# Output weights turned and split in the attention program, and the first unit's norms on VectorE

**Profile.** One profiled execution on the slowest core, in us unless ns is written; L12 is line 12 of the kernel. 1 busy time (PEld: TensorE's weight loads), 2 busy tenths in 40 slices (PEclk: granted clock), 3 DMA queues, 4 the chain that ended last, 5 costly groups with the idle time before them and its releaser, 6 DMA issues. The chain is left out here.

```text
span 1285.7 us, 28719 instructions
## 1 busy us (share of the span) xinstructions
PE 1226.4 (95%) x9690; PEld 813.7 (63%) x9690; DVE 993.7 (77%) x2048; ACT 966.1 (75%) x2066; POOL 828.4 (64%) x1652
## 2 busy tenths in 40 slices
PE   4799999999999999999999999999999689999997
PEld 4456666666666666666666666666665377788886
DVE  3678788887888787888788887887778876677776
ACT  4677787777877787877787778877787377788886
POOL 1666677767767776767677768766675177344443
PEclk8899999999999999999999999999999789999999
DMA  6000000000000000000000000000000200555452
GB/s 160 2 1 2 2 2 1 2 1 2 2 2 1 1 2 1 2 1 2 1 2 1 2 2 1 2 2 2 2 1 2 68 1 16 118 100 109 99 108 44
DMA packets 36609, 27.98 MB, mean 22 GB/s; under 512 B 8832, under 2 KB 34688, under 8 KB 36480
## 3 DMA queue, kind: packets, MB, share of 16 engines
q1 hardware_dynamic: 35296, 25.92, 9.0%
q10 hardware_dynamic: 1184, 0.40, 0.1%
HBM read 24.09 MB, written 2.23 MB: 20 GB/s over the span
## 5 line engine op out<-in xcount | busy, mean ns | idle before, releaser
L911 ACT ACTIVATE probs<-bank,neg_max 128x512 f32<-128x512 f32 x512 | 347.3, 683 | 212.2 <-DVE neg_max L1051 211.4
L1051 DVE TENSOR_REDUCE neg_max<-bank 128x1 f32<-128x512 f32 x512 | 329.6, 686 | 138.9 <-PE bank L701 137.0
L745 PE MATMUL bank<-probsT,qkv 128*64 128x512 f32 x1024 | 275.1, 617 | 0.3 <-DVE probsT L1211 0.3
L701 PE MATMUL bank<-operands 64*128 64x512 f32 x1536 | 247.4, 426 | 2.8 <-ACT probs L911 2.3
L721 PEld LDWEIGHTS T<-ident,probs 64*128 64x128 f32 x4080 | 167.6, 138 | 46.8 <-issue 20.9
L671 PEld LDWEIGHTS bank<-operands,hT_h 128*128 128x128 f32 x254 | 47.8, 188 | 198.6 <-issue 196.0
L721 PE MATMUL T<-ident,probs 64*128 64x64 f32 x4080 | 170.8, 223 | 2.8 <-issue 1.4
L701 PEld LDWEIGHTS bank<-operands 64*128 64x128 f32 x1536 | 124.7, 185 | 64.0 <-issue 42.3
L1255 POOL TENSOR_TENSOR sq<-qkv 128x256 f32<-128x256 f32 x252 | 150.1, 614 | 15.6 <-ACT qkv L890 15.6
L1057 DVE COPY probsT<-T 128x1024 f32<-128x1024 f32 x128 | 155.6, 1216 | 0.1
L1877 POOL TENSOR_TENSOR hid_l<-act_out,hid_h 128x512 fp32r<-128x512 f32 x64 | 82.8, 1294 | 104.7 <-ACT hid_h L1776 104.7
(11 more groups left out here) (263 smaller groups left out, 2359.3 us busy)
## 6 DMA issues: line engine op xcount, KB each, us to landing
probsT<-gate_scratch SPq DMA_DIRECT2D x64, 256.0 KB, 4.7
out<-x_all SPq DMA_DIRECT2D x8, 256.0 KB, 4.6
probsT<-in_L_ffn_fc_w SPq DMA_DIRECT2D x1, 1024.0 KB, 8.8
raw<-in_L_attn_Wq SPq DMA_DIRECT2D x1, 512.0 KB, 4.6
raw<-in_L_attn_Wk SPq DMA_DIRECT2D x1, 512.0 KB, 7.7
raw<-in_L_attn_Wv SPq DMA_DIRECT2D x1, 512.0 KB, 8.9
raw_o<-in_L_attn_Wo SPq DMA_DIRECT2D x1, 512.0 KB, 8.6
route<-in_L_ffn_sh_w SPq DMA_DIRECT2D x2, 256.0 KB, 5.7
```

The costliest lines, as they stand in the source:

```text
L701: last = nc.tensor.matmul(s_bank(hp, 2 * pair + head)[:], own[rows, q, toks], own[rows, k], start=((q, k) == (QH, KH)), stop=(q == QL))
L745: last = nc.tensor.matmul(O_BANK[rows, :], qkv[:, hp % 4, j, cols], probsT[:, hp % 2, head, j], start=(j == 0), stop=(j == NT - 1), skip_g ...
L911: nc.scalar.activation(probs[:, i % 4], s_bank(hp, i)[:], ACT.Exp, bias=neg_max[:, i:i + 1], accum_out=row_sum[:, hp % 2, i:i + 1]).then_i ...
L1051: nc.vector.reduce_max(neg_max[:, i:i + 1], s_bank(hp, i)[:], AX.X, negate=True).then_inc(max_done, 1)
```

**Old kernel.**

| what | value |
|---|---|
| median of 3 runs | 1292.74 us (1290.89 to 1293.46) |
| profiled execution, its own time | 1287.54 us |
| its span, first to last instruction | 1285.7 us |
| TensorE busy, share of the span | 1226.4 us, 95% |
| VectorE | 993.7 us, 77% |
| ScalarE | 966.1 us, 75% |
| GpSimd | 828.4 us, 64% |
| mean granted TensorE clock | 0.983 |

**Reference program.**

```python
mod = (silu(c) @ wmod)                      # six vectors per batch: sa, ca, ga, sb, cb, gb
h = layernorm(x) * (1 + ca) + sa
q, k, v = (h @ W.T, split in 16 heads of 64, for W in (Wq, Wk, Wv))
q = q / max(norm(q), 1e-12) * q_scale       # over the 64 of a head
k = k / max(norm(k), 1e-12) * k_scale
o = softmax(q @ k.T * 64 ** -0.5) @ v
x = x + ga * (o @ Wo.T + bo)
```

**Change tried.** The transposes of Wo, the copy of its high part and the subtraction of its low part leave the first program. In the attention program TensorE transposes Wo after the eight front projections, into the front banks 3 and 4 (`T2`); ScalarE copies the high part ahead of `high_q(0, 0)`, and VectorE subtracts the low part ahead of `low_q(0, 0)`. The raw weights are loaded into `h2_all`, which is written much later, by the same DMA in the same place of the queue. The matmuls of the modulation vectors write bank 6 and no longer wait for a subtraction. For unit 0, VectorE sums the squares tile by tile (4 sums of 128 x 256 in place of one of 128 x 1024), does the three Newton steps in nine operations (GpSimd's form has twelve) and both multiplications; GpSimd waits for them before the squares of unit 1. All later units are as before. The first transposes of `probs` also wait for the low part of Wo.

```diff
+            raw_o = h2_all[:, 0:H * DH]
+            def wo_half(part, half):
+                return part[:].rearrange("p h c -> p (h c)")[:, half * 512:(half + 1) * 512]
...
-                        sp.dma_start(raw_o[:], Wo).then_inc(s_w[3], 16)
+                        sp.dma_start(raw_o, Wo).then_inc(wo_in, 16)
...
                     def _(pe):
                         pe.wait_ge(s_ident, 2)
-                        for n in range(4):
+                        for n in range(3):
                             pe.wait_ge(s_w[n], 16)
...
                         pe.wait_ge(s_silu, 3)
-                        pe.wait_ge(s_wl, 1)
                         for v in range(6):
-                            last = nc.tensor.matmul(bank[0][:, v * B:(v + 1) * B], wmod_sb[:, v * C:(v + 1) * C],
+                            last = nc.tensor.matmul(bank[6][:, v * B:(v + 1) * B], wmod_sb[:, v * C:(v + 1) * C],
                                                     siluT[:], start=True, stop=True)
...
                     def _(act):
-                        for j in range(8):
+                        for j in range(6):
                             act.wait_ge(s_wt, j + 1)
...
                     def _(dve):
-                        for j in range(8):
+                        for j in range(6):
                             dve.wait_ge(s_wh, j + 1)
...
+            WO_FRONT = 3
+            WO_BANKS = FRONT_BANKS[WO_FRONT:WO_FRONT + WO_HALVES]
+            def norm_parts(hp, part):
+                rows = qkv[:, hp % 4, :, part * P:(part + 1) * P].rearrange("p t (n d) -> p t n d", d=DH)
+                scale = rn[:].rearrange("p (t n) -> p t n", n=4)[:, :, 2 * part:2 * part + 2]
+                return rows, scale.unsqueeze(3).to_broadcast([P, NT, 2, DH])
...
                     def transpose_probs(u, pair):
                         pe.wait_ge(p_done, S_TILES * u + 2 * pair + 2)
+                        if u == 0 and pair == 0:
+                            pe.wait_ge(wo_low, WO_HALVES)
...
+                    def transpose_wo():
+                        pe.wait_ge(wo_in, 16)
+                        pe.wait_ge(pj_copied, WO_FRONT + WO_HALVES)
+                        for half in range(WO_HALVES):
+                            for r in range(4):
+                                chunk = 4 * half + r
+                                last = nc.tensor.transpose(WO_BANKS[half][:, r * P:(r + 1) * P],
+                                                           raw_o[:, chunk * P:(chunk + 1) * P], ident[:])
+                            last.then_inc(wo_turned, 1)
...
                             project(w, w, 0, t, front=NT * w + t)
+                    transpose_wo()
                     transpose_q(0, 0, (h1_done, 1))
                     transpose_k(0, 0)
...
+                    for half in range(WO_HALVES):
+                        act.wait_ge(wo_turned, half + 1)
+                        nc.scalar.activation(wo_half(wo_h, half), WO_BANKS[half][:], ACT.Copy).then_inc(wo_high, 1)
                     high_q(0, 0)
                     high_k(0, 0)
...
+                    def normalise_first():
+                        dve.wait_ge(rn_guess, 1)
+                        for _ in range(3):
+                            link(dve, nc.vector.tensor_tensor(rn_t[:], rn[:], rn[:], ALU.mult))
+                            link(dve, nc.vector.tensor_tensor(rn_t[:], rn_t[:], ss_half[:], ALU.mult))
+                            link(dve, nc.vector.scalar_tensor_tensor(out=rn[:], in0=rn_t[:], scalar=1.5, in1=rn[:],
+                                                                     op0=ALU.add, op1=ALU.mult))
+                        for part in range(2):
+                            rows, by = norm_parts(0, part)
+                            nc.vector.tensor_tensor(rows, rows, by, ALU.mult).then_inc(qn_done, 1)
...
                     for t in range(NT):
                         split_h1(0, t)
-                    sum_squares(0)
+                    for t in range(NT):
+                        dve.wait_ge(sq_done, t + 1)
+                        last = nc.vector.reduce_sum(ss[:, 4 * t:4 * (t + 1)],
+                                                    sq[:, t].rearrange("p (n d) -> p n d", d=DH), AX.X)
+                    last.then_inc(ss_done, 1)
                     guess_norms(0)
+                    normalise_first()
+                    for half in range(WO_HALVES):
+                        dve.wait_ge(wo_high, half + 1)
+                        nc.vector.tensor_tensor(wo_half(wo_l, half), WO_BANKS[half][:],
+                                                wo_half(wo_h, half).bitcast(F32), ALU.subtract).then_inc(wo_low, 1)
                     low_q(0, 0)
                     low_k(0, 0)
...
-                    normalise_qk(0, 0)
+                    pool.wait_ge(qn_done, 2)
                     for t in range(NT):
                         square_projection(1, 1, t)
```

More of the change, by code:

```diff
@@ L319, in adaln_attention_moe @@
             x_in = sem("x_in")
+            wo_in = sem("wo_in")
+            wo_turned = sem("wo_turned")
+            wo_high = sem("wo_high")
+            wo_low = sem("wo_low")
+            WO_HALVES = 2
+            raw_o = h2_all[:, 0:H * DH]
+            def wo_half(part, half):
+                return part[:].rearrange("p h c -> p (h c)")[:, half * 512:(half + 1) * 512]
             def tile_of(b, t):
@@ L365, in adaln_attention_moe @@
                 raw = sb("raw", [P, 3, HP, C])
-                raw_o = sb("raw_o", [P, H * DH])
                 wmod_sb = sb("wmod_sb", [P, 6 * C])
@@ L376, in adaln_attention_moe @@
                 qs_col = sb("qs_col", [P, HP])
-                s_w = [sem(f"s_w{i}") for i in range(4)]
+                s_w = [sem(f"s_w{i}") for i in range(3)]
                 s_mod_in = sem("s_mod_in")
@@ L382, in adaln_attention_moe @@
                 s_wh = sem("s_wh")
-                s_wl = sem("s_wl")
                 s_exp = sem("s_exp")
@@ L435, in _, with weight_part @@
                                 for r in range(4):
-                                    chunk = 4 * half + r
-                                    src = raw[:, n, chunk] if n < 3 else raw_o[:, chunk * P:(chunk + 1) * P]
-                                    last = nc.tensor.transpose(bank[2 * n + half][:, r * P:(r + 1) * P], src, ident[:])
+                                    last = nc.tensor.transpose(bank[2 * n + half][:, r * P:(r + 1) * P],
+                                                               raw[:, n, 4 * half + r], ident[:])
                                 last.then_inc(s_wt, 1)
                         pe.wait_ge(s_silu, 3)
-                        pe.wait_ge(s_wl, 1)
                         for v in range(6):
-                            last = nc.tensor.matmul(bank[0][:, v * B:(v + 1) * B], wmod_sb[:, v * C:(v + 1) * C],
+                            last = nc.tensor.matmul(bank[6][:, v * B:(v + 1) * B], wmod_sb[:, v * C:(v + 1) * C],
                                                     siluT[:], start=True, stop=True)
                         last.then_inc(s_mod, 1)
[L448 to L451, removed]
+                    def weight_part(part, j):
+                        return part[:, j // 2, j % 2 * 512:(j % 2 + 1) * 512]
                     @block.scalar
@@ L458, in _ @@
                         nc.scalar.activation(eT[:], cT[:], ACT.Exp, scale=-1.0).then_inc(s_exp, 1)
-                        for j in range(8):
+                        for j in range(6):
                             act.wait_ge(s_wt, j + 1)
[L461 to L465, removed]
+                            nc.scalar.activation(weight_part(wqkv_h, j), bank[j][:], ACT.Copy).then_inc(s_wh, 1)
+                        act.wait_ge(x0_in, 16)
+                        ln_rows(act, 0, 0)
                     @block.vector
@@ L480, in _ @@
                         guess_std(dve, 0)
-                        for j in range(8):
+                        for j in range(6):
                             dve.wait_ge(s_wh, j + 1)
-                            nc.vector.tensor_tensor(weight_part((wqkv_l, wo_l), j // 2, j % 2), bank[j][:],
-                                                    weight_part((wqkv_h, wo_h), j // 2, j % 2).bitcast(F32),
-                                                    ALU.subtract).then_inc(s_wl, 1)
+                            nc.vector.tensor_tensor(weight_part(wqkv_l, j), bank[j][:],
+                                                    weight_part(wqkv_h, j).bitcast(F32), ALU.subtract)
                         dve.wait_ge(s_small, 9 * 16)
@@ L490, in _ @@
                         dve.wait_ge(s_mod, 1)
-                        nc.vector.tensor_copy(mod_sb[:], bank[0][:, 0:6 * B]).then_inc(s_mc, 1)
+                        nc.vector.tensor_copy(mod_sb[:], bank[6][:, 0:6 * B]).then_inc(s_mc, 1)
                         dve.wait_ge(s_mc, 1)
@@ L1258, in normalise_qk @@
                         pool.wait_ge(rn_guess, w + 1)
```

(9 more changed lines are left out.)

**Estimate beforehand.** The prediction took a chain of single steps in the first 39 us, with no engine full, as the bound; 1.4 + 2.85 - 0.1 + 0.5 = 4.65 us, from 1292.74 to 1288.1 us, 8 in 10 between 1286.0 and 1290.4.

**Outcome.** Run time stayed within half a per cent, down by 0.35%.

The changed kernel took 1286.54 us (median of 10 runs, 1282.36 to 1289.08), beside 1292.55 us for the kernel before (10 runs, 1289.86 to 1294.10). The ratio on record is 0.9965, with a 95% interval of 0.9952 to 0.9977: faster by 4.5 us, with an interval of 3.0 to 6.2. The two medians lie 6.0 us apart, near the upper end of it.

The account below looks back on a forecast made before the run.

Parts of the forecast that it names:

- the gain from the clock: Between 34 and 39 us: a shorter, part-filled gap may keep TensorE's higher clock level; 0.5 us gained, 1.5 at most.
- The first program: End of first program: without the output weights' last subtractions, scale and modulation arithmetic waits for small loads alone; 1.4 us gained.
- The norms: First unit's norms: 0.85 us saved on the sum, 1.6 on Newton steps, 0.4 on the first multiplication; 2.85 together.
- The added work: Before first scores: two transposed banks, copies and 1.3 us of subtractions, mostly hidden in waits and q's transposes; 0.1 us charged.
- The strongest way to the other side: First q and k split: loaded VectorE and added transposes delay it, later units lose spacing; 1296 us; chance of slower 0.04.

**Why the prediction was right, and where it was wrong.**

The kernel went from 1292.55 to 1286.54 us (ratio 0.9965, 0.9952 to 0.9977); 1288.1 was forecast, in a range of 1286.0 to 1290.4, from a sum of 4.65 us, all of it at the start. The direction and the place were right. One step did not hold, the gain from the clock, and the scatter from run to run was not thought of. At the end of the first unit the lead was 3.8 us, less than the sum; between the medians it was 6.0, more than the sum. That the measured time came as near to the forecast as it did is in part luck, though a gain of 3.7 us would have lain in the range too.

**The main cause.** Two steps ahead of the first scores became shorter, and the 64 units of attention behind them moved forward as one block. With the output weights moved alone, attention started 1.3 us earlier and the first unit ended 1.3 us earlier; with the norms on VectorE alone, the first unit ended 2.6 us earlier, 0.2 of it from an earlier start of attention. Together they ended it 3.8 us earlier (49.6 against 53.4 us), and 3.6 us were left at the last unit (996.2 against 999.8). The 3.8 are made up of 1.74 us from the end of the first program, 0.13 from squares that ended sooner, 2.86 from the norms and 0.45 from q's transposes, less 0.24 for the added subtractions and 1.15 for a low clock behind k.

**The first program, forecast 1.4 us: right, 1.3 to 1.74 measured.** The forecast took it that without the last two subtractions only the small loads hold up VectorE. It did wait for them alone, 1.30 us. The program then ends when they land, and the start of attention moved by 0.4 us between the profiles in which the weights had moved (18.03 to 18.46).

**The norms, forecast 2.85 us: right, 2.86 measured.** From the end of the last square to the clamp of the sums: 1.29 us before and 0.49 after, so 0.8 saved (0.85 forecast). Guess and Newton steps: from the clamp to the first multiplication 4.09 us before and 2.38 after, so 1.7 (1.6 forecast). The multiplication to the transposes of q: 1.10 and 0.75, so 0.35 (0.4 forecast). The two multiplications took 2.05 us on GpSimd and 1.29 on VectorE, a factor of 1.6. The Trainium skill, page "Trainium Architecture — The Big Picture", section "The five engines, in one table", puts GpSimd at about half VectorE's speed in streaming elementwise work; the trace agrees in direction and gives less at 512 columns.

**The added work, forecast 0.1 us: under-sized, 0.24 measured.** The split of q came 1.66 us after the start of its transposes with the weights' subtractions ahead of it, and 1.42 without them. The prediction took it that ScalarE's copy would hide them at the low clock; but the transposes of q ran at the upper level (0.66 us in place of 1.11), and the copy was done before VectorE was free.

**The clock, forecast a gain of 0.5 us: 0.45 won and 1.15 lost.** The step that failed was that a shorter gap before the transposes of q would keep the upper level from there on. The transposes of q did have it (0.66 us in place of 1.11), and that won 0.45 us; they had it as well with the norms alone on VectorE and no weights' transposes ahead of them. But the clock then fell in the next wait, 1.9 us until k's transposes, and was at 0.50 (1.2 GHz) until 44 us, while in the profile of before it was back soon after 40. From the subtraction of k to the end of the first unit 16.07 us passed in place of 14.91, and the lead shrank from 4.95 us to 3.8. With discarded transposes in the waits before q and before k the clock stayed at 1.00 (2.4 GHz), k's transposes took 0.63 us in place of 1.09, and the stretch behind its subtraction took 14.89 us. So it was the clock that took the 1.15 us, and not the other engines' work on the first scores.

The loss is not the changed kernel's alone. The kernel before took 14.91 us for this stretch in its own profile. With discarded matmuls added only at the experts, a millisecond later, it took 16.06 in another, where the clock stayed at 0.50 until after 50 us; all three profiles of the changed kernel without discarded transposes at the start took 16.05 to 16.07. Against the second profile of before nothing of the lead was lost. How often the kernel before loses the 1.15 us is open, with two profiles. So the sign of the whole term is negative against the first profile of before, and not shown in general. The Trainium skill, page "TensorE: Matmul & The Clock Gate", section "HAM oscillation — how this bites in real kernels", describes TensorE falling back to its lower level in waits of some 3 to 5 us for loads, so that the next piece of work starts slow. The traces agree with the pattern but show it in shorter waits: 1.9 us ahead of k's transposes, and 0.5 to 0.7 us at the expert biases, there in some executions only.

**The strongest way to the other side did not come.** The prediction saw it in VectorE, which would be late for q and k, so that the later units would lose their spacing. It was late by 0.24 us for q, not by several, and the units kept their spacing: the lead was 3.8 us at the first unit and 3.6 at the last.

**What the prediction left out.** The forecast of 1288.1 took the start's gain off a median as if runs of one kernel were equal. They are not. Where the experts begin, TensorE waits 0.5 to 0.7 us three times for the added biases, and in some executions the clock falls there. The stretch from the last unit to the first transposes back to tokens took 127.8 to 128.6 us in four profiles where the clock stayed at 1.00 there, and 132.2 or 132.3 in three where it fell for longest, so some 4 us. The profiled execution of the changed kernel was one of these; it was longer than that of before (span 1286.5 against 1285.7 us) although it was 3.6 us ahead at the last unit. The profiled one of before, at 1287.54 us, was shorter than all ten of its timed runs (1289.86 to 1294.10). With two discarded matmuls in each of these waits, in both kernels and on one chip, the kernel before took 1288.03 us and the changed one 1284.32: 3.7 us apart, and by an estimate from their spread 2.2 to 5.2. That agrees with the lead at the last unit, 3.6 us in the first pair of profiles and 4.3 in this one. The 6.0 us between the medians is not explained by a second gain of the change. More of the slower executions may have fallen to the kernel before: filling the waits at the experts took 3.8 us from it on one chip (1291.79 to 1288.03), nearly the whole price of the low clock there, while five of the ten runs of the changed kernel were fast without it (1282.4 to 1285.2). This is argued and not shown: there is one profile of a kernel per set of runs, and the median of the kernel before was 1292.55, 1290.48 and 1291.79 us in three sets.

**What to carry to other kernels.**

Ahead of a pipeline that is full later, look at the serial steps first: of the 3.8 us won ahead of the first unit's end here, 3.6 were left after the last of 64. Small dependent steps belong on the engine with the shortest step (0.21 us apart on VectorE here, 0.3 on GpSimd), and work that is first needed later belongs out of the way. When such a change shortens a wait, look at TensorE's granted clock in the stretch behind it: a gap that remains can cost a part of what the shorter one won, and a few discarded matmuls in it, where a bank is free, tell in one run whether it does. And before two profiles are compared by their spans, compare the granted clock stage by stage: some 4 us came and went with it in one stage here, as much as the change was worth. One profile of each kernel does not say how often it falls.

**What the runs showed of the hardware.**

Being busier did not bring TensorE's clock back sooner. From 34 to 39 us TensorE was busy for 4.37 of 5 us in the changed kernel and 3.14 in the kernel before, both at 0.50; from 39 to 44 us it was at 0.50 with 4.82 us busy in the one, and at 0.87 with 3.78 in the other. At the lower level the same work takes longer, so busy time is no measure of work done there.

The same kernel can keep or lose the upper level at the same place. The changed kernel with the experts' waits filled transposed k at the upper level in one profile (0.63 us) and at the lower in the other (1.09), with the same wait in front of it, 1.90 and 1.89 us. The kernel before was back at 1.00 soon after 40 us in one profile and after 50 us in the other.

The price came in two sizes only. From the subtraction of k to the first reciprocal the eight profiles took 14.9 us (three of them) or 16.06 (five, within 0.02 us), though the clock came back anywhere from 43 to 50 us in the five. Why the price does not grow with the time at the lower level is open.
